# Two graph-attention layers on one core: steps of two pairs of heads, score banks shared with the turned heads, no loop

### What does this kernel compute?

```python
h = maximum(layernorm(x), 0)
x = x + attention0(h)          # 8 heads, with a layernorm (gamma, beta) of its own in front
h = maximum(layernorm(x), 0)
x = x + attention1(h)          # 4 heads

def attention(h, mask):        # for each graph
    q, k, v = h @ w_qkv        # split into heads of 64
    scores = where(mask, (q @ k.T) * 64 ** -0.5, very_low)
    probs = softmax(scores)    # 256 x 256 for each head
    return concat(probs @ v) @ w_out + b_out
```

### Which lines change?

A step now holds two pairs of heads, so a turn has three steps: two for the first layer of graph n and one for the second layer of graph n-1. In a step TensorE first multiplies the values of the step two before, then makes the scores of its own step, then does jobs, turns the probabilities of the step before, and does more jobs. The four heads of a step have one PSUM bank each, which holds first the scores of a step and then the turned probabilities of the step before; so a turn waits until VectorE has taken the new scores, and the next scores wait until ScalarE has copied the turned heads. `masked` is gone: VectorE writes into `probs` and ScalarE exponentiates in place. The jobs, their banks and the graphs they serve are ordered anew, several tiles lose their second buffer, the loads of `adj` move to SyncE's queue, the weights arrive in smaller parts, the memsets of `carrier` are dropped, one turn of lead-in is dropped, and all turns are written out.

```diff
-    STEPS = PAIRS0 + PAIRS1
-    FIRST_TURN, LAST_TURN = -2, G + 1
-    FULL_FIRST, FULL_LAST = 3, G - 4
-    LOOPS = (FULL_LAST - FULL_FIRST + 1) // 2
+    STEPS = 3
+    HEADS = 4
+    FIRST_TURN, LAST_TURN = -1, G + 1
...
-    def run(eng, one_turn):
-
-        for n in range(FIRST_TURN, FULL_FIRST):
-            one_turn(Turn(n))
-        with eng.Fori(0, LOOPS) as i:
-            one_turn(Turn(FULL_FIRST, i))
-            one_turn(Turn(FULL_FIRST + 1, i))
-        for n in range(FULL_LAST + 1, LAST_TURN + 1):
-            one_turn(Turn(n))
...
     JOBS = {
-        ("qk0", 0): (1, 1), ("qk0", 1): (0, 1), ("turn1", 0): (2, -1), ("out1", 0): (0, -2),
-        ("qk0", 2): (1, 1), ("qk1", 0): (2, -1), ("v1", 0): (1, -1), ("qk0", 3): (0, 1),
-        ("qk1", 1): (2, -1), ("v0", 0): (1, 1), ("v0", 1): (0, 1), ("turn0", 0): (2, 2), ("out0", 0): (0, 0),
+        ("qk0", 2): (1, 0), ("out0", 0): (2, -1), ("qk0", 3): (0, 0),
+        ("turn1", 0): (1, -1), ("v0", 0): (2, 0), ("v0", 1): (0, 0), ("qk1", 0): (1, -1), ("qk1", 1): (2, -1),
+        ("turn0", 0): (0, 1), ("v1", 0): (1, -1), ("out1", 0): (2, -2), ("qk0", 0): (0, 1), ("qk0", 1): (2, 1),
     }
...
-        scores = [bank("scores_even"), bank("scores_odd")]
-        turned = [bank("turned_even"), bank("turned_odd")]
+        head_bank = [bank(f"head{h}") for h in range(HEADS)]
         attended = bank("attended")
         jobs = [bank(f"jobs{b}") for b in range(BANKS)]
...
+            # TensorE
+            def attend(S):
...
+                wait_if(pe, attn_low, steps_before(S))
+                for q in range(2):
+                    pe.wait_ge(probsT_written, HEADS * steps_before(S) + 2 * q + 2)
+                    for t in range(T):
+                        for e in range(2):
...
+                            last = pe.matmul(attended[HEAD * e:HEAD * (e + 1), q * N:(q + 1) * N], v,
+                                             probsT[:, 2 * q + e, t, :], start=(t == 0), stop=(t == T - 1))
+                last.then_inc(attended_done, 1)
+
+            def score(S):
...
+                for q in range(2):
...
+                    wait_if(pe, probsT_written, HEADS * (steps_before(S - 1) - 1) + 2 * q + 2)
+                    if not step_exists(S - 2):
+                        wait_if(pe, scores_taken, HEADS * (steps_before(S) - 1) + 2 * q + 2)
+                    for t in range(T):
+                        for c, (a, k) in enumerate(((hi, hi), (hi, lo), (lo, hi))):
+                            for e in range(2):
+                                rows = slice(HEAD * e, HEAD * (e + 1))
+                                last = pe.matmul(head_bank[2 * q + e][:, t * N:(t + 1) * N],
+                                                 a[rows, t * P:(t + 1) * P], k[rows, N:2 * N],
+                                                 start=(c == 0), stop=(c == 2))
+                    last.then_inc(scores_done, 1)
+
+            def turn_probs(S):
...
+                for h in range(HEADS):
+                    pe.wait_ge(probs_written, HEADS * steps_before(S) + h + 1)
+                    if step_exists(S + 1):
+                        pe.wait_ge(scores_taken, HEADS * steps_before(S + 1) + h + 1)
...
+                            last = pe.transpose(head_bank[h][:, c * N + t * P:c * N + (t + 1) * P],
+                                                probs[:, S % 2, h, t, c * P:(c + 1) * P], identity[:, :])
+                    last.then_inc(turned_done, 1)
...
-            def one_turn(turn):
-                for s in range(STEPS):
-                    if has_step(turn, s):
-                        score(turn, s)
-                    if has_step_before(turn, s):
-                        turn_probs(turn, s)
-                    for j in EARLY[s]:
-                        job(turn, j)
-                    if has_step_before(turn, s):
-                        attend(turn, s)
-                    for j in LATE[s]:
-                        job(turn, j)
+            for n in range(FIRST_TURN, LAST_TURN + 1):
+                S = STEPS * n
+                attend(S - 2)
+                score(S)
+                job(n, ("qk0", 2))
+                job(n, ("out0", 0))
+                turn_probs(S - 1)
+                job(n, ("qk0", 3))
+                S = STEPS * n + 1
+                attend(S - 2)
+                score(S)
+                job(n, ("turn1", 0))
+                job(n, ("v0", 0))
+                job(n, ("v0", 1))
+                turn_probs(S - 1)
+                job(n, ("qk1", 0))
+                job(n, ("qk1", 1))
+                S = STEPS * n + 2
+                attend(S - 2)
+                score(S)
+                job(n, ("turn0", 0))
+                job(n, ("v1", 0))
+                job(n, ("out1", 0))
+                turn_probs(S - 1)
+                job(n, ("qk0", 0))
+                job(n, ("qk0", 1))
...
+            # ScalarE, first step of a turn (the others alike, copies and jobs between the exponentials)
+            def copy_turned(S, h):
...
+                act.wait_ge(turned_done, HEADS * steps_before(S) + h + 1)
+                wait_if(act, attended_done, steps_before(S))
+                act.activation(probsT[:, h, :, :], head_bank[h][:, :].rearrange("p (t n) -> p t n", t=T),
+                               ACT.Copy).then_inc(probsT_written, 1)
...
+                attended_high(S - 2)
+                exps(S, 0)
+                job(n, ("qk0", 2))
+                exps(S, 1)
+                exps(S, 2)
+                exps(S, 3)
+                for h in range(HEADS):
+                    copy_turned(S - 1, h)
+                job(n, ("qk0", 3))
...
+            # VectorE, third step of a turn
+                norm0_apply(n + 1)
+                invert(S - 1, 3)
+                attended_low(S - 2)
+                take_scores(S, (0, 1))
+                job(n, ("turn0", 0))
+                take_scores(S, (2, 3))
+                h0_low(n)
+                invert(S, 0)
+                invert(S, 1)
+                job(n, ("out1", 0))
+                make_mask0(n + 1)
+                job(n, ("qk0", 0))
+                invert(S, 2)
+                invert(S, 3)
+                job(n, ("qk0", 1))
```

More of the change, by code:

```diff
@@ L74, in graph_attention, with job_exists @@
     JOBS = {
[3 rows of a table removed]
-    }
-    EARLY = [[("qk0", 0)], [("turn1", 0), ("out1", 0)], [("qk1", 0)], [("qk0", 3)], [("v0", 0)], [("out0", 0)]]
-    LATE = [[("qk0", 1)], [("qk0", 2)], [("v1", 0)], [("qk1", 1)], [("v0", 1), ("turn0", 0)], []]
-    assert [j for s in range(STEPS) for j in EARLY[s] + LATE[s]] == list(JOBS)
[3 rows of a table added]
+    }
     BANKS = 3
     SPLIT = ("qk0", "qk1", "turn0", "turn1")
[L86 to L94, removed]
+    def job_exists(n, j):
+        return exists(n + JOBS[j][1])
@@ L95, in bank_jobs_before @@
+    def bank_jobs_before(n, j):
+        bank = JOBS[j][0]
+        total = sum(clamp(n + shift) for b, shift in JOBS.values() if b == bank)
         for other in JOBS:
-            if other == job:
+            if other == j:
                 return total
[L98 to L104, removed]
+            total += JOBS[other][0] == bank and job_exists(n, other)
@@ L106, in splits_before, with filled, drained @@
+    def filled(n, j):
+        return bank_jobs_before(n, j) + 1
+    def drained(n, j):
+        return bank_jobs_before(n, j) + job_exists(n, j)
+    def splits_before(n, j):
         total = sum(clamp(n + shift) for (name, _), (_, shift) in JOBS.items() if name in SPLIT)
         for other in JOBS:
-            if other == job:
+            if other == j:
                 return total
[L110 to L157, removed]
-    def run(eng, one_turn):
-        for n in range(FIRST_TURN, FULL_FIRST):
-            one_turn(Turn(n))
-        with eng.Fori(0, LOOPS) as i:
-            one_turn(Turn(FULL_FIRST, i))
-            one_turn(Turn(FULL_FIRST + 1, i))
-        for n in range(FULL_LAST + 1, LAST_TURN + 1):
-            one_turn(Turn(n))
+            total += other[0] in SPLIT and job_exists(n, other)
@@ L326, in graph_attention, with attention_output @@
         block = ctx.enter_context(nc.Block())
[L328 to L335, removed]
+        def attention_output(S, tile0, tile1):
+            u = S % STEPS
+            return tile0[:, 2 * u:2 * u + 2, :] if u < 2 else tile1[:, :, :]
         @block.sync
         def _(sp):
-            def load_weights():
-                for chunk, (raw, _, _, source) in enumerate(chunks):
-                    sp.dma_start(raw, source).then_inc(w_loaded[chunk], 16)
-            def one_turn(turn):
[L344 to L363, removed]
@@ new lines, in load_pair, with one_turn @@
+            def load_pair(p):
+                for k in range(K):
+                    for half in range(2):
+                        at = half * INNER0 + p * PAIR
+                        sp.dma_start(w0_raw[:, k, at:at + PAIR], w0_in[:, k, at:at + PAIR]).then_inc(w_loaded[p], 16)
```

(288 more changed lines are left out.)

484 lines of the change are left out of this document (188 added, 296 removed).

### What does the profiler show before the change?

How to read it: one execution, slowest core, us unless ns; L and a number is a source line. 1 busy time by engine, 2 the same in 40 slices (tenths; PEclk the granted TensorE clock), 3 DMA queues, 4 the chain that set the end, 5 groups by cost and what they waited for, 6 DMA issues and landing times.

```text
span 1260.1 us, 32205 instructions
## 1 busy us (share of the span) xinstructions
PE 1191.6 (95%) x9856; PEld 979.1 (78%) x9856; DVE 918.1 (73%) x3845; ACT 845.8 (67%) x2470; POOL 548.2 (44%) x650
## 2 busy tenths in 40 slices
PE   4899999999999999999999999999999999999986
PEld 3678887887878878787887878878788787888864
DVE  5788776777767788776777777777776787777663
ACT  2677766676767667676676666767676676777773
POOL 1344534444434444344444344444344443444442
PEclk9999999999999999999999999999999999999998
DMA  4001100001000100000011001010001010000000
GB/s 154 22 18 31 31 23 14 29 25 30 23 23 17 30 25 30 22 21 22 25 29 30 21 14 29 25 30 27 24 13 30 25 29 22 24 19 23 18 12 19
DMA packets 45809, 34.00 MB, mean 27 GB/s; under 512 B 19344, under 2 KB 44688, under 8 KB 45712
## 3 DMA queue, kind: packets, MB, share of 16 engines
q1 hardware_dynamic: 27728, 28.32, 7.4%
q10 hardware_dynamic: 17984, 4.72, 1.6%
HBM read 24.64 MB, written 8.39 MB: 26 GB/s over the span
## 4 chain that ended last, share of the span: by engine, by line
PE 82%; issue 6%; POOL 4%; DVE 4%; ACT 3%; DMA 0%; DVEq 0%; POOLq 0%; ACTq 0%
PE jobs L831 42%; PE attended L822 14%; PE scores_even L781 10%; PE turned_even L796 7%; PE turned_odd L796 6%; POOL probs L384 3%; PE jobs L904 2%; ACT probs L462 1%; PE scores_odd L781 1%; DVE stats L613 1%; POOL ln_scale L393 1%; DVE masked L573 1%; ACT attn_hi L481 1%; DVE weights_lo L549 0%; ACT probsT L472 0%
## 5 line engine op out<-in xcount | busy, mean ns | idle before, releaser
L384 POOL TENSOR_TENSOR probs<-probs,inverse 128x512 f32<-128x512 f32 x384 | 399.2, 1040 | 592.4 <-DVE inverse L600 592.4
L462 ACT ACTIVATE probs<-masked,shift 128x256 f32<-128x256 f32 x768 | 381.5, 500 | 101.9 <-DVE shift L583 101.8
L822 PE MATMUL attended<-probsT,values 128*64 128x256 f32 x1536 | 209.5, 394 | 6.7 <-ACT probsT L472 6.7
L472 ACT ACTIVATE probsT<-turned_even 128x512 f32<-128x512 f32 x192 | 114.2, 595 | 138.3 <-PE turned_even L796 138.2
L831 PE MATMUL jobs<-h0T_hi,weights_hi 128*128 128x256 f32 x512 | 156.0, 305 | 7.6 <-DVE weights_lo L549 6.0
L600 DVE RECIPROCAL inverse<-sums 128x2 f32<-128x2 f32 x384 | 62.6, 163 | 134.4 <-ACT probs L462 134.4
L573 DVE CUSTOM_DVE_ANT_0 masked<-scores_odd,mask 128x256 f32<-128x256 f32 x384 | 159.7, 417 | 0.0
L573 DVE CUSTOM_DVE_ANT_0 masked<-scores_even,mask 128x256 f32<-128x256 f32 x384 | 146.7, 419 | 12.3 <-issue 12.3
L822 PEld LDWEIGHTS attended<-probsT,values 128*64 128x64 f32 x1536 | 94.4, 137 | 68.7 <-issue 21.6
L796 PE MATMUL turned_even<-identity,probs 128*128 128x128 f32 x768 | 127.1, 288 | 20.1 <-POOL probs L384 20.1
L462 ACT ACTIVATION_READ_ACCUMULATOR probs<-masked,shift 128x1 f32 x768 | 145.5, 190 | 0.0
(11 more groups left out here) (85 smaller groups left out, 3424.0 us busy)
## 6 DMA issues: line engine op xcount, KB each, us to landing
x_in<-in_x SPq DMA_DIRECT2D x32, 256.0 KB, 2.8
x_again<-in_x SPq DMA_DIRECT2D x32, 256.0 KB, 2.7
out_x<-y SPq DMA_DIRECT2D x32, 256.0 KB, 2.2
adj<-in_adj ACTq DMA_DIRECT2D x64, 64.0 KB, 2.0
weights<-in_w SPq DMA_DIRECT2D x1, 1024.0 KB, 5.9
weights<-in_w SPq DMA_DIRECT2D x1, 768.0 KB, 11.1
weights<-in_w SPq DMA_DIRECT2D x1, 512.0 KB, 8.3
bias_rows<-in_bias ACTq DMA_DIRECT2D x2, 256.0 KB, 7.6
```

Source lines behind the costliest of these rows:

```text
L384: pool.tensor_tensor(pair, pair, inverse[:, s % 2, head, :].unsqueeze(2).to_broadcast([P, T, N]), ALU.mult).then_inc(probs_written, 1)
L462: last = act.activation(probs[:, s % 2, head, t, :], masked[:, s % 2, head, t, :], ACT.Exp, bias=shift[:, s % 2, head, t:t + 1], scale=SCA ...
L472: act.activation(probsT[:, k, head, :, :], turned[head][:, :].rearrange("p (t n) -> p t n", t=T), ACT.Copy).then_inc(probsT_written, 1)
L822: last = pe.matmul(attended[HEAD * head:HEAD * (head + 1), 0:N], v, probsT[:, k, head, t, :], start=(t == 0), stop=(t == T - 1))
```

### How long did it take before?

| what | before |
|---|---|
| median of 3 runs | 1268.39 us (1267.81 to 1268.65) |
| span of the profiled execution, first to last instruction | 1260.1 us |
| PE, matmul busy | 1191.6 us, 95% |
| PEld, weight loads (overlap PE) | 979.1 us, 78% |
| DVE (VectorE) busy | 918.1 us, 73% |
| ACT (ScalarE) busy | 845.8 us, 67% |
| POOL (GpSimd) busy | 548.2 us, 44% |
| chain that ended last | PE 82%, issue 6%, POOL 4%, DVE 4%, ACT 3% |
| instructions, data moved | 32205, 34.00 MB |
| mean granted TensorE clock | 0.991 of 2.4 GHz |

### What happened to the run time?

Change in run time: -6.3%.

The changed kernel takes 1187.28 us (median; 1186.66 to 1188.0), the kernel before 1268.1 us beside it. The ratio is 0.937, with a 95% interval of 0.9349 to 0.939: 81 us less.

A forecast was written before the change was run, and what follows sets the result against it. The prediction took TensorE, busy for 95% of the span, to set the pace. From 1268 us it took 86 for changes of kind and 38 for loop ends, giving 1144, then added 12 for waits: 1156 us, between 1128 and 1200.

The forecast's parts named there:

- fewer changes between kinds of product: On TensorE, 24 changes of kind a graph become 9; fifteen fewer at 0.18 us save 86 us for 32 graphs.
- no ends of loop passes: With all turns written out, 13 ends of loop passes go, at 2.96 us each: 38 us saved.
- a small allowance for new waits: VectorE and ScalarE have about half a microsecond of slack at several places; 12 us allowed for waits and longer tail.
- The rival: Bank handover doesn't fit behind jobs: 1.5 us exposed in each of 96 double steps, 144 us, about 1288 us; slower 0.04.

### Why was the prediction right in direction and 31 us too low?

The forecast was 1156 us (1128 to 1200), from three terms: fewer changes between kinds of product, no ends of loop passes, and a small allowance for new waits. The time was 1187.28 us, against 1268.1 us before. Roughly, writing out the loop took off 42 us and the new steps 84, and a wait that the forecast hadn't seen put 48 back.

**What made the kernel faster.** Two causes were priced by runs of their own.

- TensorE sets the pace, and it pays at each change between jobs or transposes, scores, and value products. The forecast counted 24 such changes a graph before and 9 after, priced one at 0.18 us and the whole at 86 us. The count was one too high: the last of the six old steps has no jobs behind its values, so there were 23, and fourteen went. A run that put one projection between the scores of the two pairs, and so added two changes a graph and no wait, took 10.4 us more: 0.16 us each. Fourteen fewer for 32 graphs are then 72 us by that price. The traces agree. With the loop alone written out, the old steps take 1126.5 us from the first graph's first residual sum (`x_mid`) on VectorE to the last's (63.0 to 1189.5 us); the new steps without the wait told of below take 1055.4 us (54.0 to 1109.4). Of the 83.4 us between the spans of these two kernels 71.1 lie there; the start has 9.0 and the end 3.3, for which the forecast had no term and which no run took apart. The Trainium skill says on its page "TensorEngine Tiling (Array Packing)", section Key Properties, that changing the tiling mode drains TensorE. The trace agrees in where the charge falls: scores use 64 of the array's rows, values 64 of its columns, jobs and transposes all of it, and jobs behind transposes pay nothing that shows (1.43 us for twelve against 1.61 behind values).
- The end of a loop pass held TensorE up. The forecast was 38 us for 13 passes. With the loop alone written out the kernel took 1224.18 us beside 1266.7: 42.5 us, or 3.3 us a pass.

**The step that failed: the allowance for waits.** The forecast followed VectorE and ScalarE through a step, found about half a microsecond of slack at several places, and allowed 12 us for waits and a longer tail. Its slack can only rest on durations of the kernel before, and it didn't ask what would run beside what. The new order puts the second normalization and the second layer's mask on VectorE behind the last two reciprocals, and exactly these release GpSimd's normalizations of heads, behind which GpSimd adds to the residual. These are the two lines of VectorE before, in the changed kernel, and with GpSimd held back (busy us, mean ns):

```profile
L653 DVE TENSOR_SCALAR h<-x_mid,moments,ln_scale 128x256 f32<-128x256 f32 x64 | 23.4, 407 | 1.1 <-POOL ln_scale L393 1.1
L725 DVE TENSOR_SCALAR mask<-adj 128x512 bf16<-128x512 uint8 x32 | 27.3, 852 | 0.0
```

```profile
L580 DVE TENSOR_SCALAR h<-x_mid,moments,ln_scale 128x256 f32<-128x256 f32 x64 | 67.9, 1101 | 31.4 <-POOL ln_scale L313 31.4
L647 DVE TENSOR_SCALAR mask<-adj 128x512 bf16<-128x512 uint8 x32 | 47.0, 1469 | 0.0
```

```profile
L583 DVE TENSOR_SCALAR h<-x_mid,moments,ln_scale 128x256 f32<-128x256 f32 x64 | 23.5, 410 | 31.4 <-POOL ln_scale L313 31.4
L650 DVE TENSOR_SCALAR mask<-adj 128x512 bf16<-128x512 uint8 x32 | 13.4, 419 | 0.0
```

The two instructions of the normalization rose from 407 to 1101 ns on average and the mask from 852 to 1469, so VectorE came to the drain of the fourth projection so late that the scores of the second pair waited: 43.0 us in the span, once a graph. With GpSimd merely held back until these instructions were done, and VectorE's order untouched, they took 410 and 419 ns, the wait fell to 4.9 us and the kernel took 1139.21 us. So GpSimd's work at this place cost 48 us, where 12 were allowed for all waits. Without it the forecast's sum of 1144 us before the allowance would have been 5 us too high. That it comes so near is in part luck: the changes of kind were put some 14 us too high (86 against 72), the loop's ends 4 us too low, and the start and the end, 12 us, had no term.

The Trainium skill has the rule for this on its page "SBUF — State Buffer", section Who interferes with whom: VectorE and GpSimd share one pair of ports; a `tensor_scalar` from SBUF to SBUF can take both of VectorE's, and whichever engine issues second is blocked. The trace agrees: GpSimd started first by 0.07 us, and the two VectorE instructions lasted 2.17 us beside its 2.08. Whether each was held off altogether or slowed isn't shown.

The first layer's mask in the third step became slower too, beside GpSimd: its two instructions have means of 823 and 1100 ns in place of 410 and 426. They are as slow in the kernel of 1139.21 us. So a slower instruction alone didn't cost the 48 us; it did where scores waited behind it.

The trace of before had a warning. The first normalization's instructions of the same form lay between 399 and 829 ns there, and at 617.6 us one took 822 ns while GpSimd normalized a head (617.23 to 618.27) and the next, after it, 403. The second layer's mask lay between 416 and 1392 ns.

**The rival.** The forecast's way to the other side was that the shared banks would expose 1.5 us in each of 96 steps. In the whole span TensorE waited only 0.4 us for VectorE to take scores out of a bank, and no wait of scores for ScalarE's copies shows (0.7 us, once, ahead of value products). The handover fits; the exposed wait was elsewhere, in one step of three.

**What stays open.** Value products beside scores in the old one-pair steps made the written-out kernel 10.7 us slower, though an undisturbed step became 0.19 us shorter: VectorE and ScalarE came onto the chain. So the fewer changes are had here together with the second step of lag; how much the lag brings by itself wasn't measured. The other parts of the change (exponentials in place, the loads on another queue, smaller parts of the weights, the shorter lead-in) weren't run alone either.

### What carries over to other kernels?

Count how often the saturated engine changes between kinds of product, price one change from the trace (the first product against the next), and group the work until few are left, but check that the reordered work gives the other engines as much time as before. When a reordering changes what runs beside what, don't carry durations of VectorE instructions from SBUF over from the old trace: look at their smallest and largest time there, and ask whether GpSimd is busy at their new place. A wait put on an engine with room can be worth more than an overlap.

### What did the runs show of the hardware that was not expected?

- VectorE's normalization instructions from SBUF to SBUF beside GpSimd's took 2.7 times their time alone (means 1101 and 410 ns; two in 2.17 us against 0.74 with the overlap of their ends), while GpSimd lost 2% there. VectorE's busy time fell from 954.4 to 876.9 us when they were kept apart in one step of three: a busy share can contain standing still.
- The end of a loop pass costs 3.3 us here. The old kernel with all turns written out moved 1.33 MB of instructions on one of its queues where the loop had 0.33, and its turns lie 36.54 us apart as inside a pass: no pause that shows.
